# A blend whose product reads its weights from PSUM, and a convolution split into 128 and then 52 output columns

### What does this kernel compute?

```python
offset = conv2d(x, off_w, off_b, pad)
mask = 2.0 * jax.nn.sigmoid(conv2d(x, mod_w, mod_b, pad))
off = offset.reshape(B, k * k, 2, H, W)
py = base_y + off[:, :, 0]
px = base_x + off[:, :, 1]
sampled = bilinear_sample(x, py, px) * mask[:, None]
return jnp.einsum('bckhw,ock->bohw', sampled, reg_w.reshape(O, C, k * k))
```

### What was edited?

The product becomes a `tensor_tensor` whose second input is `ps_w`, a new tensor in PSUM. `ps_w` holds the weights of 30 taps for the 12 pairs of pixel block and corner (360 numbers per partition). DVE fills it (`spread`) with one copy from `omw` before tap 0 and then every 30 taps, between the two sums of the last tap that reads the old contents. The two sums become `tensor_tensor` too, with both inputs and the output in SBUF as before. PSUM was fully used, so `ps_c2` and `ps_o` now share one bank; so that they never hold data at the same time, the convolution of a group now does all 49 matmuls of 128 output columns first and then the 49 of 52 (`share_at` deals out 98 single matmuls over the same 52 blend taps), and ahead of the first of 52 PE waits until DVE has read all four tiles of the group before from `ps_o`. The waits are otherwise the same.

```diff
@@ -18,6 +18,7 @@
 HR = CH // W + 2 * PAD
 REST = 3 * TAPS - 128
 WIN_TAP = 35
+HALF_TAPS = 30
 NG = B * GI
 RING = 6
 KF = 16
@@ -260,9 +261,11 @@
 
         ps_y = ctx.enter_context(nc.psum_tensor("ps_y", [128, 2, CH], F32))
         ps_t = [ctx.enter_context(nc.psum_tensor(f"ps_t{h}", [C, CH], F32)) for h in range(2)]
+        ps_w = ctx.enter_context(nc.psum_tensor("ps_w", [128, 4 * 3, HALF_TAPS], F32))
         ps_c = ctx.enter_context(nc.psum_tensor("ps_c", [128, CH], F32))
-        ps_c2 = ctx.enter_context(nc.psum_tensor("ps_c2", [REST, CH], F32))
-        ps_o = ctx.enter_context(nc.psum_tensor("ps_o", [128, 3 * TAPS], F32))
+        ps_shared = ctx.enter_context(nc.psum_tensor("ps_shared", [128, CH], F32))
+        ps_c2 = ps_shared[0:REST, :]
+        ps_o = ps_shared[:, 0:3 * TAPS]
         ps_s = ctx.enter_context(nc.psum_tensor("ps_side", [128, 4, C], F32))
 
         params = sem("om_params")
@@ -285,7 +288,8 @@
         gathered = [sem(f"gathered{s}") for s in range(RING)]
         first_corner = sem("first_corner")
         weighted = sem("weighted")
-        paired = sem("paired")
+        weights_spread = sem("weights_spread")
+        added = sem("corners_added")
         blended = sem("blended")
         turned = sem("turned")
         copied = sem("copied")
@@ -313,6 +317,7 @@
         NTILE = NG * 4
         AHEAD = 4
         LAG = 2
+        assert TAPS == 2 * HALF_TAPS
         X_FIRST, X_STEP = 14, 28
         work = ExitStack()
         block = work.enter_context(nc.Block())
@@ -332,7 +337,7 @@
             for gr in range(1, NG):
                 i = n - BEGIN[gr]
                 if 0 <= i < SPAN[gr]:
-                    return gr, 49 * i // SPAN[gr], 49 * (i + 1) // SPAN[gr]
+                    return gr, 98 * i // SPAN[gr], 98 * (i + 1) // SPAN[gr]
             return None
 
         def group_at(n, late):
@@ -528,7 +533,7 @@
                 if gr > 1:
                     act.wait_ge(om_done, 4 * gr)
                 nc.scalar.activation(cT[:, :], ps_c[:, :], ACT.Copy)
-                nc.scalar.activation(cT2[:, :], ps_c2[:, :], ACT.Copy).then_inc(cT_copied, 1)
+                nc.scalar.activation(cT2[:, :], ps_c2, ACT.Copy).then_inc(cT_copied, 1)
 
             def root_x(c):
                 act.wait_ge(var_ready, c + 1)
@@ -582,7 +587,7 @@
             def rows(m):
                 st = Steps(dve, step, m * PER)
                 dve.wait_ge(om_done, m + 1)
-                st.then(nc.vector.tensor_tensor(P[:], ps_o[:, :].rearrange("p (a t) -> p a t", a=3), base[:], ALU.add))
+                st.then(nc.vector.tensor_tensor(P[:], ps_o.rearrange("p (a t) -> p a t", a=3), base[:], ALU.add))
                 dve.sem_inc(om_read, 1)
                 dve.sem_inc(mod_ready, 1)
 
@@ -615,23 +620,31 @@
                 assert st.n == WEIGHT_STEPS
                 dve.sem_inc(offsets_ready, 1)
 
+            def spread(n):
+                g, k = divmod(n, TAPS)
+                if g:
+                    dve.wait_ge(om_loaded[g % 2], 32 * ((g + 1) // 2))
+                else:
+                    dve.wait_ge(offsets_ready, 4)
+                nc.vector.tensor_copy(ps_w[:, :, :], omw[g % 2][:, :, k:k + HALF_TAPS]).then_inc(weights_spread, 1)
+
             def blend(n):
                 g, k = divmod(n, TAPS)
-                part = lambda lo, hi: G[k % RING][:, :, lo * C:hi * C].rearrange("p j (c d) -> p j c d", c=hi - lo)
-                whole = lambda c: G[k % RING][:, :, c * C:(c + 1) * C]
+                corners = lambda lo, hi: G[k % RING][:, :, lo * C:hi * C]
+                three = corners(1, 4).rearrange("p j (c d) -> p j c d", c=3)
+                h = k % HALF_TAPS
                 dve.wait_ge(gathered[k % RING], (n // RING) * 64 + 64)
-                nc.vector.scalar_tensor_tensor(part(1, 4), part(1, 4), 1.0,
-                                               omw[g % 2][:, :, k:k + 1].to_broadcast([128, 12, C])
-                                               .rearrange("p (j c) d -> p j c d", j=4),
-                                               ALU.mult, ALU.mult).then_inc(weighted, 1)
+                dve.wait_ge(weights_spread, n // HALF_TAPS + 1)
+                nc.vector.tensor_tensor(three, three, ps_w[:, :, h:h + 1].to_broadcast([128, 12, C])
+                                        .rearrange("p (j c) d -> p j c d", j=4), ALU.mult).then_inc(weighted, 1)
                 dve.wait_ge(first_corner, n + 1)
                 dve.wait_ge(weighted, n + 1)
-                nc.vector.scalar_tensor_tensor(part(0, 2), part(2, 4), 1.0, part(0, 2), ALU.mult, ALU.add)\
-                    .then_inc(paired, 1)
+                nc.vector.tensor_tensor(corners(0, 2), corners(2, 4), corners(0, 2), ALU.add).then_inc(added, 1)
+                if h == HALF_TAPS - 1 and n + 1 < NT:
+                    spread(n + 1)
                 dve.wait_ge(turned, n + 1)
-                dve.wait_ge(paired, n + 1)
-                nc.vector.scalar_tensor_tensor(acc[n % 3][:, :, :], whole(1), 1.0, whole(0), ALU.mult, ALU.add)\
-                    .then_inc(blended, 1)
+                dve.wait_ge(added, n + 1)
+                nc.vector.tensor_tensor(acc[n % 3][:, :, :], corners(1, 2), corners(0, 1), ALU.add).then_inc(blended, 1)
 
             def measure(g, br):
                 dve.wait_ge(evacuated, g * NBR + br + 3)
@@ -666,6 +679,7 @@
             for m in range(AHEAD):
                 rows(m)
                 weights(m)
+            spread(0)
             for n in range(NT + 5):
                 g, k = divmod(n, TAPS)
                 if n < NT:
@@ -703,7 +717,7 @@
                 if m:
                     pe.wait_ge(win_loaded[1], 16 * (HR - 8))
                 pe.wait_ge(om_read, m + 1)
-                out = ps_o[:, :].rearrange("p (a t) -> p a t", a=3)
+                out = ps_o.rearrange("p (a t) -> p a t", a=3)
                 for tap in conv_taps:
                     ky, kx = divmod(tap, 7)
                     last = nc.tensor.matmul(out[:, :, 0:columns(tap)],
@@ -717,13 +731,16 @@
                     pe.wait_ge(xr_loaded[gr % 2], 16 * ((gr + 1) // 2))
                     if gr > 1:
                         pe.wait_ge(cT_copied, gr - 1)
-                for tap in range(lo, hi):
+                if lo <= 49 < hi:
+                    pe.wait_ge(om_read, 4 * gr + 1)
+                for i in range(lo, hi):
+                    rest, tap = divmod(i, 49)
                     ky, kx = divmod(tap, 7)
                     rows = xr[gr % 2][:, ky:ky + 8, kx:kx + W]
                     cols = wom[:, tap, :, :].rearrange("c a t -> c (a t)")
-                    nc.tensor.matmul(ps_c[:, :], cols[:, 0:128], rows, start=(tap == 0), stop=(tap == 48))
-                    last = nc.tensor.matmul(ps_c2[:, :], cols[:, 128:128 + REST], rows, start=(tap == 0), stop=(tap == 48))
-                if hi == 49:
+                    last = nc.tensor.matmul(ps_c2 if rest else ps_c[:, :], cols[:, 128:128 + REST] if rest else cols[:, 0:128],
+                                            rows, start=(tap == 0), stop=(tap == 48))
+                if hi == 98:
                     last.then_inc(convolved, 1)
 
             def turn_conv(m):
```

### What does the profiler show before the change?

One profiled execution on the slowest core, in us unless ns is written; L12 is line 12 of the kernel. 1 busy time (PEld: TensorE's weight loads), 2 busy tenths in 40 slices (PEclk: granted clock), 3 DMA queues, 4 the chain that ended last, 5 costly groups with the idle time before them and its releaser, 6 DMA issues. The chain is left out here.

```text
span 7700.1 us, 63816 instructions
## 1 busy us (share of the span) xinstructions
PE 5662.3 (74%) x16608; PEld 2740.6 (36%) x16608; DVE 4714.2 (61%) x5704; ACT 2581.2 (34%) x6416; POOL 5182.4 (67%) x4363
## 2 busy tenths in 40 slices
PE   4877777777777777677777777777555665899998
PEld 3322323222222222222222222222222222677777
DVE  3575766666666656666565656565656534566665
ACT  1232323322222222323232323232322243366664
POOL 2888888888888888888888888888888820122221
PEclk9989889898899898998989998989777677899999
DMA  7666666666666666666665656565656565555555
GB/s 216 171 194 175 194 180 198 183 180 175 176 177 178 175 178 173 181 171 186 168 186 162 188 163 187 164 183 163 184 164 176 163 214 193 183 150 148 147 153 175
DMA packets 593353, 1362.45 MB, mean 177 GB/s; under 512 B 108104, under 2 KB 273864, under 8 KB 591312
## 3 DMA queue, kind: packets, MB, share of 16 engines
q0 software_dynamic: 327680, 1044.66, 48.4%
q1 hardware_dynamic: 237088, 295.80, 12.1%
q10 hardware_dynamic: 28336, 19.10, 0.8%
HBM read 1243.49 MB, written 115.72 MB: 177 GB/s over the span
## 5 line engine op out<-in xcount | busy, mean ns | idle before, releaser
L472 POOL DMA_INDIRECT G<-table,om x3840 | 4912.7, 1279 | 1222.1 <-issue 947.4
L623 DVE SCALAR_TENSOR_TENSOR G<-G,omw 128x1536 f32<-128x1536 f32 x960 | 1687.9, 1758 | 1924.9 <-DMA G<-table,om 1898.0
L507 ACT ACTIVATE G<-G,om 128x128 f32<-128x128 f32 x3840 | 1226.8, 390 | 4131.5 <-DMA G<-table,om 4100.0
L754 PE MATMUL ps_y<-sT,R 128*128 128x512 f32 x3840 | 2312.3, 735 | 91.1 <-ACT sT L515 86.0
L742 PE MATMUL ps_t<-ident,acc 128*128 128x128 f32 x3840 | 724.9, 319 | 1675.7 <-DVE acc L633 1655.3
L742 PEld LDWEIGHTS ps_t<-ident,acc 128*128 128x128 f32 x3840 | 468.3, 157 | 2519.0 <-DVE acc L633 2415.6
L629 DVE SCALAR_TENSOR_TENSOR G<-G 128x1024 f32<-128x1024 f32 x960 | 1176.3, 1225 | 104.6 <-DVE G L623 4.1
L754 PEld LDWEIGHTS ps_y<-sT,R 128*128 128x128 f32 x3840 | 807.5, 233 | 769.7 <-issue 642.7
L1487 POOL DMA_DIRECT2D ut<-spec_dram x512 | 262.7, 513 | 892.0 <-PE ps_v L1568 636.8
L1553 DVE TENSOR_TENSOR vl<-ps_v,vh 128x512 fp32r<-128x512 f32 x1024 | 658.4, 686 | 333.1 <-ACT vh L1502 333.1
L724 PE MATMUL ps_c<-xr,wom 128*128 128x512 f32 x1470 | 805.9, 631 | 0.0
(11 more groups left out here) (181 smaller groups left out, 2183.8 us busy)
## 6 DMA issues: line engine op xcount, KB each, us to landing
tt<-kern_dram SPq DMA_DIRECT2D x512, 192.0 KB, 3.4
G<-table,om POOLq DMA_INDIRECT x3840
y_dram<-yb SPq DMA_DIRECT2D x64, 512.0 KB
yin<-y_dram SPq DMA_DIRECT2D x16, 2048.0 KB, 8.4
ut<-spec_dram POOLq DMA_DIRECT2D x256, 96.0 KB, 3.3
spec_dram<-spec_hi SPq DMA_DIRECT2D x64, 256.0 KB, 2.6
ut<-spec_dram POOLq DMA_DIRECT2D x256, 48.0 KB, 3.0
om_dram<-om_next SPq DMA_DIRECT2D x60, 150.0 KB
```

The costliest lines, as they stand in the source:

```text
L472: pool.indirect_dma_start(G[k % RING][:, j, :], None, tables[g // GI], bass.IndirectOffsetOnAxis(ap=om[g % 2][:, j, 0, k:k + 1].bitcast(I3 ...
L507: last = nc.scalar.activation(G[k % RING][:, j, 0:C], G[k % RING][:, j, 0:C], ACT.Copy, scale=om[g % 2][:, j, 1, k:k + 1])
L623: nc.vector.scalar_tensor_tensor(part(1, 4), part(1, 4), 1.0, omw[g % 2][:, :, k:k + 1].to_broadcast([128, 12, C]) .rearrange("p (j c) d - ...
L754: last = nc.tensor.matmul(ps_y[:, half, :], R[:, k, 128 * half:128 * half + 128], sT[n % 2][:, :], start=(k == t0), stop=(k == ends[br] - 1))
```

### How fast was the old version?

| what | value |
|---|---|
| median of three runs (lowest, highest) | 7705.32 us (7692.78, 7707.71) |
| the profiled execution | 7701.75 us |
| its span | 7700.1 us |
| busy in the span: PE, DVE, ACT, POOL | 5662.3, 4714.2, 2581.2, 5182.4 us |
| DMA, mean over the span | 177 GB/s |
| mean granted clock of TensorE | 0.886 of full |

### Faster or slower?

New time over old: 0.8693, so faster.

The changed kernel takes 6697.56 us, the median of four runs (6683.35 to 6707.63), beside 7706.51 for the kernel before: a ratio of 0.8693, 95% interval 0.8674 to 0.8712. The prediction was 6680 in 6500 to 7000. The profiled execution took 6683.35 us with a span of 6681.7, 1018 less than before.

The account below looks back on a forecast made before the run. POOL's gathers, some held by DVE instructions with two SBUF tensors, were taken as the bound. 954 taps x (6.344 - 5.27) = 1025 us off 7702 gave 6677, with small terms 6680 us, range 6500 to 7000.

Parts of the forecast that it names:

- The bound and the hold: Blend stage: POOL's gathers bound it; DVE instructions with two SBUF tensors hold gathers, the product costing 1.33 us a tap.
- the choice between nothing and all of 1.33 us: Product with weights in PSUM: its hold of 1.33 us a tap stays or goes entirely; taken as all gone.
- one SBUF tensor does not: DVE instructions over gathers: two SBUF tensors hold a gather, a single one leaves it free at about 0.95 us.
- The product's duration: Blend product on DVE: reading weights from PSUM is no dearer, 1.75 to 1.76 us; by a documented rule 0.065 us longer.
- The sums' hold: Blend sums on DVE: as tensor_tensor they still hold gathers, giving back part of the gain; mean pace 5.26, taken as 5.27 us.
- The estimate for taps out of phase: The 22% of taps where DVE is behind: four gathers lose 0.6 us to both sums, pace 5.60 us.
- The formula for the regular taps: Taps where DVE waits for the gather: pace from one gather held until the first sum's end, 5.09 to 5.24, taken 5.17 us.
- The rest of the edit: The 32 copies into PSUM, the reordered convolution and its new wait: hidden in slack, costed at nothing.
- Rival 1: Blend stage: PE at its lower clock or DVE falling behind bounds near 5.5 to 5.9 us a tap; 6900 to 7280 us; chance 0.14.
- Rival 2: Blend sums: as tensor_tensor they stop holding gathers too, pace 5.00 us a tap; 6420 us; chance 0.06.
- Rivals 3 and 4: Product: any second tensor holds gathers, 7700 us, chance 0.05; or also dearer out of PSUM, 7807 us at 0.11 us, chance 0.03.
- The sum: Whole kernel: 954 taps at 5.27 instead of 6.344 us save 1025 us.

### Why was the prediction right?

- **The bound and the hold** were read rightly in the main. The gain is in the gathers' duration (1014 us by the means), and the product's place in memory makes all of it, as its return to SBUF showed. That the choice between nothing and all of 1.33 us fell on all rested on instructions with a single tensor; the exchange of inputs and the operations have now closed that gap. The prediction's "one SBUF tensor does not" was too wide, as an instruction of the tiles shows (last section); it costs next to nothing here.
- **The product's duration**: 1.76 taken, 1.752 measured. The rule that made it 0.065 us longer (the Trainium skill, VectorE: DVE Perf Modes, The TRN2 errata) is not seen in this trace, which has it 6 ns shorter.
- **The sums' hold**: 5.26 to 5.27 a tap forecast, 5.28 measured. That it came so close is in part luck, as three of its parts were looser than the total. Landing takes 2.74 us in the rows above, while I took the middle of 2.50 and 2.80. DVE waits for gathers in 650 of 960 taps, 68%, while I kept the 78% of before. Both make the pace longer. The estimate for taps out of phase counted the last sum's hold, which the first sum shields, and that makes it shorter; they nearly cancel. The formula for the regular taps was incomplete, as the shorter product showed; here it applied, since most of the held gathers are the one that it describes.
- **The rest of the edit at nothing**: right, ratio 0.9994.
- **Rivals.** Rival 1 fell: no other bound at 5.28 nor at 5.00. Rival 2 fell with the gather at 2808.26: the sums hold. The kernel with its sums freed takes 6419, rival 2's 6420. Rivals 3 and 4 fell with the product's free gathers.
- **The sum**: 1025 us forecast, 1018 measured between the profiled executions, 1009 between the medians.

### What carries over to other kernels?

When an engine bounds by many equal instructions, look at their shortest against their mean, and lay the slow ones beside what the other engines run at that moment; a bound engine that never waits can still lose a fifth of a stage's time (6.34 us a tap here against 5.00). For indirect DMAs from GpSimd, try to move one of two SBUF inputs of the longest VectorE instruction into PSUM, and cost what remains by phase: an instruction that holds is cheaper or dearer by where it starts against the gathers, and one that is shortened or moved can make the kernel slower. Before corners or channels are interleaved to get a one-input instruction, price the strided access.

### What did the runs show of the hardware?

- A gather is held when it starts between 0.05 us after the start of a VectorE instruction with two SBUF inputs and some 0.15 before its end; it then ends 0.82 after that instruction, however long it was held. In the changed kernel's trace that holds for all 781 gathers that start so under a first sum, and in the shorter product's for all 779. One that starts earlier or later isn't held, and one that starts under a long product out of PSUM takes 0.95.
- One VectorE instruction with a single SBUF input holds too. With both sums out of PSUM, four gathers start 0.05 us into the `tensor_scalar` that clamps the points' positions (`P<-P`, with two constants) and end 0.82 after it, 0.04 to 0.05 late. The rows are DVE's and then POOL's. Other instructions with one SBUF input don't hold (`bn_stats`, `tensor_reduce`); which property sets this one apart was not tested.

```profile
1254.15 0.22 DVE L595 TENSOR_SCALAR P<-P 128x120 f32<-128x120 f32 x1
```

```profile
1254.19 0.99 POOL L477 DMA_INDIRECT G<-table,om  x1 [0.30 <-issue]
```

- 0.53 us less VectorE work a tap cost 4% of the time. The prediction's formula had it as a gain.
- VectorE at a stride: reading fp32 512 bytes apart, the reduction of 2048 elements took 3669 ns against 2286 in order; writing 16 bytes apart, the product of 1536 took 2939 against 1752. The Trainium skill (SBUF — State Buffer, Door 1: The DMA port swizzle) speaks of 16-byte lines in SBUF and of a penalty for each access that crosses to a new one, which agrees with both in direction; the runs give its size, 0.68 and 0.77 ns an element. ScalarE writes corner 0 into the same tile beside most of these products, but that explains little: the 134 products beside which it wrote nothing into the tile took 2884 ns in the mean.
